# Small weights loaded from GpSimd's queue, and ScalarE's row sums placed between its DMA issues

**Trace summary.** The page is one execution under the profiler, slowest core; times in us unless marked ns, Lnnn a source line. Parts: engine busy times, 40 slices in busy tenths (PEclk is TensorE's granted clock), DMA queues, the critical chain, the costliest instruction groups (busy, mean ns, idle before and its releaser), DMA issues.

```text
span 999.3 us, 7929 instructions
## 1 busy us (share of the span) xinstructions
PE 950.5 (95%) x2566; PEld 448.9 (45%) x2566; DVE 753.4 (75%) x1140; ACT 219.2 (22%) x807; POOL 172.5 (17%) x94
## 2 busy tenths in 40 slices
PE   3969999999999999999999999999979999999995
PEld 1324344444444555454554444444434444444442
DVE  1668799998977766777667777777778977787771
ACT  0354456655511101111011000000015111111101
POOL 1566577666400000000000000000003000000000
PEclk9979999999999999999999999999988999999998
DMA  8999999999999898988988999999965799999800
GB/s 228 277 341 292 317 320 303 289 298 309 289 331 280 270 292 263 278 251 270 293 260 278 310 285 307 307 309 312 303 222 169 245 328 321 323 292 292 280 0 21
DMA packets 156233, 273.69 MB, mean 274 GB/s; under 512 B 5761, under 2 KB 35361, under 8 KB 156193
## 3 DMA queue, kind: packets, MB, share of 16 engines
q1 hardware_dynamic: 81088, 137.90, 46.4%
q10 hardware_dynamic: 75040, 135.28, 43.1%
q0 software_dynamic: 64, 0.02, 0.0%
HBM read 271.07 MB, written 2.10 MB: 273 GB/s over the span
## 4 chain that ended last, share of the span: by engine, by line
PE 85%; SPq 6%; DMA 4%; DVE 3%; ACT 1%; issue 1%; ACTq 0%; DVEq 0%
PE agg L782 80%; DMA raw<-in_adj 4%; SPq L250 3%; PE y L850 2%; SPq L261 1%; DVE turned L580 1%; PE y_own L866 1%; PE y L848 1%; PE y_own L817 1%; ACT projected L365 1%; PE rows_turned L858 0%; PE own_turned L805 0%; ACT odd L408 0%; PE sums L829 0%; SPq L288 0%
## 5 line engine op out<-in xcount | busy, mean ns | idle before, releaser
L580 DVE STREAM_TRANSPOSE turned<-raw 128x1024 f32<-128x1024 f32 x512 | 622.3, 1234 | 199.2 <-PE agg L782 162.2
L782 PE MATMUL agg<-turned,odd 128*128 128x512 f32 x1024 | 449.9, 595 | 1.2 <-ACT odd L451 1.1
L782 PEld LDWEIGHTS agg<-turned,odd 128*128 128x128 f32 x1024 | 191.8, 191 | 226.3 <-issue 219.3
L782 PE MATMUL agg<-turned,even 128*128 128x512 f32 x512 | 228.5, 605 | 17.1 <-DVE turned L580 9.4
L782 PE MATMUL agg<-turned,projected 128*128 128x512 f32 x512 | 220.6, 592 | 0.0
L330 POOL TENSOR_TENSOR projected<-raw 128x1024 f32<-128x1024 f32 x64 | 149.0, 2363 | 96.8 <-ACT projected L365 58.0
L782 PEld LDWEIGHTS agg<-turned,even 128*128 128x128 f32 x512 | 98.2, 194 | 140.9 <-issue 113.3
L782 PEld LDWEIGHTS agg<-turned,projected 128*128 128x128 f32 x512 | 97.0, 190 | 120.5 <-issue 120.3
L365 ACT ACTIVATE projected<-projected 128x256 f32<-128x256 f32 x256 | 102.4, 401 | 16.2 <-issue 14.3
L353 POOL TENSOR_TENSOR even<-even,normed_t 128x512 f32<-128x512 f32 x7 | 8.9, 1268 | 498.5 <-ACT normed_t L438 498.5
L402 ACT ACTIVATE std<-var_eps 128x4 f32<-128x4 f32 x31 | 6.4, 205 | 217.6 <-DVE var_eps L646 217.2
(11 more groups left out here) (94 smaller groups left out, 297.8 us busy)
## 6 DMA issues: line engine op xcount, KB each, us to landing
raw<-in_adj ACTq DMA_DIRECT2D x118, 1024.0 KB, 15.3
raw<-in_adj SPq DMA_DIRECT2D x118, 1024.0 KB, 13.8
raw<-in_adj SPq DMA_DIRECT2D x20, 512.0 KB, 15.8
raw<-in_adj ACTq DMA_DIRECT2D x20, 512.0 KB, 15.3
out<-even SPq DMA_DIRECT2D x32, 64.0 KB, 13.9
even<-in_x SPq DMA_DIRECT2D x8, 128.0 KB, 12.9
even<-in_x ACTq DMA_DIRECT2D x8, 128.0 KB, 13.8
normed_t<-in_L_gnn_W SPq DMA_DIRECT2D x1, 128.0 KB, 8.9
```

The lines of the kernel that those rows point to most:

```text
L580: done = nc.vector.transpose(turned[:, p % TURNED_RING].rearrange("p b (g r) -> p g b r", g=GROUPS), squares)
L782: last = nc.tensor.matmul(agg[:, k % 2, :], operand, turned[:, p % TURNED_RING, b, :], start=n == 0 and b == 0, stop=n == PAIRS - 1 and b ...
```

**Starting point.**

| | before |
|---|---|
| time, median of 3 runs | 1004.58 us (1001.38 to 1004.82) |
| the profiled execution, its time | 1001.08 us |
| its span in the trace | 999.3 us |
| TensorE busy (matmuls) | 950.5 us, 95% |
| VectorE, ScalarE, GpSimd busy | 753.4, 219.2, 172.5 us |
| moved by DMA | 273.69 MB, mean 274 GB/s |

**Task.**

```python
# L0: degree-scaled sum           (layer DEGREE)
inv_deg = 1.0 / (jnp.sum(adj, axis=1) + beta)
out = inv_deg[:, None] * (adj @ x + beta[:, None] * x) @ kernel + bias
# L1: neighbours joined to self   (layer CONCAT)
out = maximum(concatenate([x, adj @ x], -1) @ W.T + b, 0)
# L2: batch norm over the nodes   (layer BATCHNORM)
h = adj @ (x @ W) + b
h = gamma * (h - mean(h, 0)) * rsqrt(var(h, 0) + eps) + beta
out = where(h >= 0, h, 0.2 * h)
# L3: mean of the neighbours      (layer SAGE)
deg = clip(sum(adj, 1), 1.0)
out = x @ W_self + (adj @ x / deg) @ W_neigh
# after each of them
x = layernorm(x + out)
```

**Patch.** The ten loads of weights and biases leave SyncE's queue. `w0` and `bias0` are issued by GpSimd behind its folds of the first slab, the other eight by GpSimd behind chunks 2, 3 and 4. ScalarE issues its parts of the third and fourth slabs one by one, each behind a quarter of a slab's sums. The copy of a chunk's product (`copy_agg`) comes first in ScalarE's order for the next chunk, ahead of the fifth slab's issues. On TensorE the first chunk's weights move from behind pair 6 to behind pair 1 of the next chunk, and the gathering of the row sums moves out of `weights`, to behind pair 4 (6 for the first chunk). VectorE's epilogue of this layer moves from behind pairs 10, 11, 12, 14 to 12 to 15 (the first chunk's stays). The turn of `w1` moves from chunk 1 to chunk 6.

```diff
-FIRST_WEIGHTS_AT, FIRST_EPILOGUE_AT = 6, (14, 15, 15, 15)
+DEGREE_EPILOGUE_AT = (12, 13, 14, 15)
+FIRST_EPILOGUE_AT = (14, 15, 15, 15)
+FIRST_DEGREES_AT, DEGREES_AT = 6, 4
...
+        def load_part(engine, i, q, h):
+            k, t = divmod(i, SLABS)
+            a, s = divmod(k % CHUNKS, BLOCK_SET)
+            half = slice(HALF * h, HALF * (h + 1))
+            engine.dma_start(raw[lanes(q), i % RAW_RING, :, half], adj_slabs[a, s, slab_part(k, t), q][:, :, half],
+                             ).then_inc(slab_loaded[i % RAW_RING] if h else half_loaded[i], 16)
...
             for i in range(SLAB_COUNT):
                 if i >= RAW_RING:
                     free_slab(sp, i)
                 load_slab(sp, i, (0, 1))
-                if i == 1:
-                    load_constants()
...
+            def load_constants(c):
+                if c == 2:
+                    pool.dma_start(w1, w_concat).then_inc(constants_loaded, 16)
+                    pool.dma_start(bias1[:, 0, :], bias_concat.partition_broadcast(P)).then_inc(constants_loaded, 16)
+                    pool.dma_start(w2[:, :], w_batch).then_inc(constants_loaded, 16)
+                if c == 3:
...
+            fold_slab(0)
+            pool.dma_start(w0[:, :], w_degree).then_inc(first_constants_loaded, 16)
+            pool.dma_start(bias0[:, 0, :], bias_degree.partition_broadcast(P)).then_inc(first_constants_loaded, 16)
             for c in range(CHUNKS):
-                fold_slab(SLABS * c)
+                if c:
+                    fold_slab(SLABS * c)
                 fold_slab(SLABS * c + 1)
                 make_biased(c)
+                load_constants(c)
...
-            def sum_rows(c, t):
+            def sum_rows(c, t, loading=None):
                 for f in range(FOLDS):
                     act.wait_ge(rows_folded, FOLDS * (SLABS * c + t) + f + 1)
...
                     done.then_inc(rows_summed, 1)
+                    if loading is not None:
+                        if f == 0 and loading >= RAW_RING:
+                            free_slab(act, loading)
+                        load_part(act, loading, 2 + f % 2, f // 2)
...
             load(0)
             load(1)
-            load(2)
-            sum_rows(0, 0)
-            load(3)
-            sum_rows(0, 1)
-            load(4)
-
+            sum_rows(0, 0, loading=2)
+            sum_rows(0, 1, loading=3)
             for c in range(1, CHUNKS):
+                copy_agg(DEGREE, c - 1)
                 if c == 1:
-                    sum_rows(c, 0)
-                copy_agg(DEGREE, c - 1)
+                    load(RAW_RING + 1)
+                sum_rows(c, 0)
                 load(SLABS * c + 3)
                 copy_degrees(c - 1)
-                if c > 1:
-                    sum_rows(c, 0)
-                if c == 2:
-                    place_w1()
                 root(DEGREE, c - 1)
                 normalize(DEGREE, c - 1)
                 load(SLABS * c + 4)
                 sum_rows(c, 1)
+                if c == CHUNKS - 1:
+                    place_w1()
...
             def weights(layer, c):
                 if layer == BATCHNORM:
                     return
-                if layer == DEGREE:
-                    degrees(c)
...
-                    if layer == DEGREE and c == 1 and n == 7:
+                    if layer == DEGREE and c == CHUNKS - 2 and n == 7:
                         turn_w1()
-                    if last_c is not None and n == (FIRST_WEIGHTS_AT if layer == DEGREE and c == 1 else WEIGHTS_AT):
+                    if last_c is not None and n == WEIGHTS_AT:
                         weights(last_layer, last_c)
+                    if last_layer == DEGREE and n == (DEGREES_AT if last_c else FIRST_DEGREES_AT):
+                        degrees(last_c)
```

More of the change, by code:

```diff
@@ L28 @@
 LOOPS = 16 * SLABS
-CONSTANTS = 16 * 10
+FIRST_CONSTANTS, CONSTANTS = 16 * 2, 16 * 8
 EPS = 1e-5
@@ L186, in gnn_layers @@
         x_loaded = [[sem(f"x_loaded_{a}_{h}") for h in range(2)] for a in range(SLABS)]
-        loops_loaded, constants_loaded = sem("loops_loaded"), sem("constants_loaded")
+        loops_loaded = sem("loops_loaded")
+        first_constants_loaded, constants_loaded = sem("first_constants_loaded"), sem("constants_loaded")
         stored = sem("stored")
@@ L243, in load_slab @@
             a, s = divmod(k % CHUNKS, BLOCK_SET)
-            part = slab_part(k, t)
             if i <= HALVED:
                 for h in range(2):
-                    half = slice(HALF * h, HALF * (h + 1))
-                    loaded = slab_loaded[i % RAW_RING] if h else half_loaded[i]
                     for q in quadrants:
-                        engine.dma_start(raw[lanes(q), i % RAW_RING, :, half], adj_slabs[a, s, part, q][:, :, half],
-                                         ).then_inc(loaded, 16)
+                        load_part(engine, i, q, h)
                     if k == 0:
-                        load_x(engine, part, h, quadrants)
+                        load_x(engine, slab_part(k, t), h, quadrants)
             else:
                 for q in quadrants:
-                    engine.dma_start(raw[lanes(q), i % RAW_RING, :, :], adj_slabs[a, s, part, q],
+                    engine.dma_start(raw[lanes(q), i % RAW_RING, :, :], adj_slabs[a, s, t, q],
                                      ).then_inc(slab_loaded[i % RAW_RING], 16)
@@ L277, in store @@
                     sp.dma_start(out_by_chunk[a, s, q], even[lanes(q), chunk_blocks(c), :]).then_inc(stored, 16)
[L279 to L288, removed]
             for i in range(SLAB_COUNT):
@@ L337, in make_biased @@
                             pool.wait_ge(x_loaded[a][h], LOAD)
-                    pool.wait_ge(constants_loaded, CONSTANTS)
+                    pool.wait_ge(first_constants_loaded, FIRST_CONSTANTS)
                 else:
@@ L343, in make_biased @@
                                         ALU.add).then_inc(biased_made, 1)
+            def load_constants(c):
[4 more added lines that the diff above has]
+                if c == 3:
+                    pool.dma_start(w3_self[:, :], w_self).then_inc(constants_loaded, 16)
+                    pool.dma_start(w3_neighbour[:, :], w_neighbour).then_inc(constants_loaded, 16)
+                if c == 4:
+                    for to, a in ((bias2, bias_batch), (gamma2, gamma), (beta2, shift_batch)):
+                        pool.dma_start(to[:, :], a.rearrange("(p a) -> p a", a=1)).then_inc(constants_loaded, 16)
+            fold_slab(0)
+            pool.dma_start(w0[:, :], w_degree).then_inc(first_constants_loaded, 16)
+            pool.dma_start(bias0[:, 0, :], bias_degree.partition_broadcast(P)).then_inc(first_constants_loaded, 16)
             for c in range(CHUNKS):
-                fold_slab(SLABS * c)
+                if c:
+                    fold_slab(SLABS * c)
                 fold_slab(SLABS * c + 1)
                 make_biased(c)
+                load_constants(c)
+            pool.wait_ge(constants_loaded, CONSTANTS)
             nc.gpsimd.tensor_tensor(w3_self[:, :], w3_self[:, :], ident[:, :], ALU.add)
@@ L708, in chunk @@
                     turn(layer, c, n)
-                    behind = FIRST_EPILOGUE_AT if layer == DEGREE and c == 1 else EPILOGUE_AT
+                    behind = EPILOGUE_AT
+                    if last_layer == DEGREE:
+                        behind = DEGREE_EPILOGUE_AT if last_c else FIRST_EPILOGUE_AT
                     for part, at in enumerate(behind):
@@ L842, in weights @@
                 else:
-                    pe.wait_ge(constants_loaded, CONSTANTS)
+                    pe.wait_ge(first_constants_loaded, FIRST_CONSTANTS)
                 if layer == CONCAT:
```

**Effect.**

| | before | changed |
|---|---|---|
| time, median | 1004.25 us (4 runs, 1001.38 to 1004.82) | 995.74 us (4 runs, 993.77 to 995.99) |
| the profiled execution, its time | 1001.08 us | 993.77 us |
| its span in the trace | 999.3 us | 991.9 us |

A forecast was written before the change was run, and what follows sets the result against it. TensorE was taken to bound the kernel, busy 950.5 of 999.3 us. Some 4 us of the 8.0 us hole, about 1 of slow matmuls and about 1.5 of waits for sums made 6.5 us: 998 us, range 992 to 1003.

The forecast's parts named there:

- the long hole: First layer, before the second chunk: TensorE waits 8.0 us for a transposed slab; some 4 us of it are won.
- the slow matmuls: First 28 matmuls after the 8.0 us wait, 0.53 us each against 0.44: 2.5 us lost, about 1 won back.
- the waits for row sums: First layer, TensorE: smaller waits of 2.3 us; about 1.5 won, as the sums are wanted three pairs later in most chunks.
- the third slab comes about 6 us earlier: First layer: ten small loads leave SyncE's queue, freeing 8.9 us there; the third slab is expected about 6 us earlier.
- ScalarE's half of the slab: Third slab, issued from 32.35 to 42.03 us: doesn't gain, its first half-slab finished some 3 to 5 us later.
- TensorE waits 3 to 5 us at the first chunk's weights: Behind the second pair of chunk two, TensorE waits 3 to 5 us for ScalarE's copy.
- 58 to 60 us: Estimated time of ScalarE's copy for the first chunk's weights, after the second slab's sums and the fourth slab's issues.
- Its 55 us for TensorE at the weights: Time at which TensorE was to reach the first chunk's weights, behind the second pair of chunk two: about 55 us.

**Why the prediction was right.**

Forecast were 998 us (992 to 1003), 6.5 us less than before; measured were 995.74 us, 8.5 us less, and a ratio of 0.9916 (0.9891 to 0.9941). The main cause is the one it named, the ten small loads ahead of the third slab in SyncE's queue: with them alone moved the kernel took 998.45 us against 1003.27 us before, 4.8 us less, and with them alone put back into the changed kernel it took 1006.69 us. The sum was put together from other terms than it turned out to have (of the long hole 4 us, of the slow matmuls 1, of the waits for row sums 1.5), and that these came so near the measured time is in part luck: gains too small were set against losses left out.

- **Forecast: the third slab comes about 6 us earlier.** Right in kind, short in size. VectorE started on it 9.05 us earlier (58.29 to 49.24 us); its distance from the second slab fell by 8.2 us. The forecast took off time for ScalarE's half of the slab, whose issues now stand between sums. That half was no hindrance: its issues ended at 42.24 us (before: 42.03), and with them in one run again the distance stayed at 16.70 us (31.90 to 48.60 us).
- **Forecast: TensorE waits 3 to 5 us at the first chunk's weights.** This step failed. The copy came at 54.03 us and not at 58 to 60 us, and TensorE waited 0.38 us, so that of the long hole 8 us were won and not 4. The forecast gives no working for its 58 to 60 us; they would follow if the fourth slab's issues blocked ScalarE on top of its sums. In the trace these four issues took 1.48 to 2.67 us. The first two were over before GpSimd's next fold (one every 2.3 us), for which ScalarE had to wait anyhow; only the last two held it up, by 0.5 and 1.2 us. With the issues in one run again the copy came at 60.01 us and the wait was 6.98 us: there the forecast's picture holds. Its 55 us for TensorE at the weights don't fit its other step: a slab 6 us earlier leaves 2 us of the hole, which puts TensorE there at 57 us. The sum doesn't suffer, as the copy was to come later still.
- **Forecast: of the slow matmuls about 1 us is won.** Where they stood, all of it: the 20 matmuls from 55.68 us took 0.44 us each. But from 82.56 us on 12 matmuls took 8.39 us (5.25 at that rate), behind a new hole of 3.96 us; the granted clock of the stretch from 80 to 90 us was 0.69, a mean of its two levels of 2.4 and 1.2 GHz.
- **Left out of the forecast: what ScalarE's blocked queue does next.** The fifth slab's issues took 14.51 us of ScalarE, so the row sums of the first chunk were copied only at 75.07 us and VectorE stood 2.95 us for them. TensorE lost 3.96, 1.22 and 1.70 us in holes and 3.1 us to slow matmuls between 78 and 94 us. Of all that was won before, 3.5 us were left at the third pair of the third chunk (98.37 us before, 94.87 us changed), and up to 1 us of that is work that the changed kernel only does later (one gathering of row sums, 0.62 us, and the turn of `w1`, 0.38 us). Taking that one wait away, by copying the row sums ahead of the third slab's sums, moved this to 94.84 us and the time to 994.94 us, which is no gain that can be measured. The limit up to there is ScalarE's chain of issues, sums and copies: three kernels with quite different holes (the one with that copy earlier, the changed one, and the one with the issues in one run) wait just ahead of that pair for ScalarE's copy (5.64, 1.70 and 1.60 us) and reach it within 0.21 us of each other.
- **Forecast: the row sums, wanted three pairs later, save 1.5 us.** The waits went, but this term can't be booked by itself. Before, TensorE stood 3.19 us between 100 and 150 us, 1.8 of them for row sums and 1.4 for slabs; with the small loads alone moved, and the row sums wanted as early as ever, it stood 0 us there too: the slabs came earlier, and what hangs on them with it. With the small loads put back and the row sums wanted later, the waits for row sums were gone as well, but TensorE waited 3.82 and 3.23 us for ScalarE's copies instead, and nothing was won.

So of the 7.4 us between the two traces' spans, 3.5 were won up to the third pair of the third chunk and the rest up to the same pair of the fourth (131.47 us before, 123.67 us changed), mostly where TensorE stood before for slabs and row sums; the later layers neither won nor lost as much as 1 us (the second layer's first product with the weights comes 7.0 us earlier). What ScalarE's part of the change adds is not shown. With the small loads in SyncE's queue the new order costs 3.4 us (1006.69 against 1003.27 us); with them moved, the times are 998.45 us without it (ratio 0.9942, 0.9923 to 0.9961) and 995.74 us with it (0.9916, 0.9891 to 0.9941), and the two intervals overlap.

**What to carry to other kernels.**

Loads that are not wanted soon don't belong ahead of the stream that TensorE waits for, however small they are: count what they hold up in their queue (here 9 us of issues for 514 KB, and 5 us for 1.5 KB), not their bytes. When an early hole closes, look at once for the next link of the order behind it, above all on an engine whose DMA issues block its computing; a wait that is taken off one link may only move to the next. And judge such a change at a fixed piece of work further on as well as at the hole: here the kernel with the small loads alone moved had won nothing at 98 us and still ended 4.1 us earlier; by then its DMA engines had moved 29.68 MB, against 27.91 MB in the kernel before.

**What was not expected of the hardware.**

- Three loads of 0.5 KB, 128 numbers of 4 bytes each, took 1.51, 2.40 and 0.93 us to issue when they alone were put back into SyncE's queue, 4.8 us for 1.5 KB, and the third slab came 3.1 us later against the second (19.76 against 16.68 us). The Trainium skill, "DMA: Bandwidth & Descriptors", section "Specifications", says that below 512 B a transfer doesn't reach the line rate, as the engine reads, modifies and writes. The trace agrees that such loads cost far more than their bytes; it can't show how.
- The ten small loads, half a megabyte, are 1440 packets when SyncE issues them and 336 when GpSimd does. So the move to GpSimd changes what the DMA engines have to do, and not only the order of a queue; which of the two brings most of the gain is not shown.
- The share of the DMA engines' time tells nothing of this: it was 1.17 at 206 GB/s and 1.10 at 348 GB/s. The rate of a stretch does.
- A DMA issue on ScalarE took 0.32 us at 85.22 us; four issues of 512 KB from 54.11 us on took 14.51 us, and ScalarE's sums stood behind them.
- With all ten small loads issued by GpSimd at once, and with the three of 0.5 KB alone put back into SyncE's queue, the rate from 30 to 35 us was 263 and 244 GB/s, against 324 to 330 GB/s in the traces with the small loads late, already ahead of the small loads' own landing; from 15 to 30 us, before any was issued, it was 315 and 312 against 326 to 330. Why is open.
